# Softmax sums from ScalarE's accumulator, leaky ReLU in one pass, and a rewritten instruction order in a four-layer graph network

### What is the reference?

```python
def _gat(inp, adj_mask, W, a):              # layer 0, twice (the first time with no mask)
    h = jnp.matmul(inp, W)
    e = leaky_relu(f1[:, :, None] + f2[:, None, :], 0.2)     # f1, f2: h times the halves of a
    e = jnp.where(adj_mask > 0, e, NEG_INF)
    return elu(einsum('bij,bjf->bif', softmax(e, axis=2), h))
# layer 0: relu(mlp1) -> _gat -> elu + residual -> relu(mlp2) -> _gat -> elu + residual -> relu
# layer 1: four heads of additive attention with leaky ReLU, mask, softmax, elu
# layer 2: four heads of q k / sqrt(64), mask, softmax, times v, output projection
# layer 3: e = leaky_relu((x W1) (x W2)^T), mask, softmax, times (x W3), relu
```

### What does the change do?

ScalarE's parametric ReLU (slope 0.2) now reads the scores from PSUM and writes the leaky ReLU in one pass; VectorE's pass for it is gone, and VectorE takes the row maximum, negated, which is then the exponential's bias. Each exponential writes its row sum through the accumulator output, so VectorE's sums are gone in all four layers. Semaphores that layer 0's two attentions, or layers 1 and 2, shared are split in two, so that the order of the two may differ; one wait is added to `bx_hi`. The last three x loads share semaphores with the first three. `BANK_JOBS` and the call lists of TensorE, ScalarE, VectorE and GpSimd are rewritten; the functions in them do the same work otherwise.

```diff
-                def scaled(u, which):
+                def lrelu(u, which):
...
-                    nc.scalar.activation(at_(u), bank(name, u)[:, 0:T], ACT.Copy, scale=-SLOPE).then_inc(S["a_t_ready"], 1)
+                    nc.scalar.activation(az[u % A_UNITS][:, :], bank(name, u)[:, 0:T], ACT.Prelu, alpha=SLOPE).then_inc(J[name].taken, 1)
                 def exp(u, which):
-                    act.wait_ge(S["a_z_max"], at(u, 2, which))
+                    act.wait_ge(S[f"a{which + 1}_z_max"], at(u, 1, 0))
                     for g in range(G):
                         z = az[u % A_UNITS][:, g * N:(g + 1) * N]
-                        last = nc.scalar.activation(z, z, ACT.Exp, bias=a_max[u % A_UNITS][:, g:g + 1], scale=-1.0)
-                    last.then_inc(S["a_exp"], 1)
+                        last = nc.scalar.activation(z, z, ACT.Exp, bias=a_max[u % A_UNITS][:, g:g + 1], accum_out=a_sum[u % A_UNITS][:, g:g + 1])
+                    last.then_inc(S[f"a{which + 1}_exp"], 1)
...
+                    if l == 1 and 2 <= u < LAST:
+                        act.wait_ge(*full("2y", u - 2))
...
-                def b_scaled(u, g):
+                def b_lrelu(u, g):
...
-                    nc.scalar.activation(bt[bs(u)][:, g, :], bank("1s", u, g)[:, :], ACT.Copy, scale=-SLOPE).then_inc(S["b_t_ready"], 1)
+                    nc.scalar.activation(bz[bs(u)][:, g, :], bank("1s", u, g)[:, :], ACT.Prelu, alpha=SLOPE).then_inc(J["1s"].taken, 1)
...
                         last = nc.scalar.activation(bz[bs(u)][:, g, h * N:(h + 1) * N], src[:, h * N:(h + 1) * N], ACT.Exp,
-                                                    bias=b_max[bs(u)][:, g, h:h + 1], scale=-1.0)
+                                                    bias=b_max[bs(u)][:, g, h:h + 1], scale=1.0 if l == 1 else -1.0,
+                                                    accum_out=b_sum[bs(u)][:, g, h:h + 1])
...
-                def lrelu(u, which):
-                    name = ("s1", "s2")[which]
-                    dve.wait_ge(S["a_t_ready"], at(u, 2, which))
-                    nc.vector.scalar_tensor_tensor(out=az[u % A_UNITS][:, :], in0=bank(name, u)[:, 0:T], scalar=-1.0, in1=at_(u),
-                                                   op0=ALU.mult, op1=ALU.min).then_inc(J[name].taken, 1)
-                    dve.wait_ge(*taken(name, u))
-                    nc.vector.tensor_reduce(a_max[u % A_UNITS][:, :], pairs(az[u % A_UNITS][:, :]), AX, ALU.min).then_inc(S["a_z_max"], 1)
-                def total(u, which):
-                    dve.wait_ge(S["a_exp"], at(u, 2, which))
-                    link(nc.vector.tensor_reduce(a_sum[u % A_UNITS][:, :], pairs(az[u % A_UNITS][:, :]), AX, ALU.add))
-                    nc.vector.reciprocal(a_inv[u % A_UNITS][:, :], a_sum[u % A_UNITS][:, :]).then_inc(S["a_inv_ready"], 1)
+                def less_max(u, which):
+                    dve.wait_ge(*taken(("s1", "s2")[which], u))
+                    nc.vector.tensor_reduce(a_max[u % A_UNITS][:, :], pairs(az[u % A_UNITS][:, :]), AX, ALU.max, negate=True).then_inc(S[f"a{which + 1}_z_max"], 1)
+                def inverse(u, which):
+                    dve.wait_ge(S[f"a{which + 1}_exp"], at(u, 1, 0))
+                    nc.vector.reciprocal(a_inv[u % A_UNITS][:, :], a_sum[u % A_UNITS][:, :]).then_inc(S[f"a{which + 1}_inv_ready"], 1)
...
-                def b_total(u, l, g):
-                    dve.wait_ge(*((S["b_exp"], at(u, G, g)) if l == 1 else taken("2s", u, g)))
-                    link(nc.vector.tensor_reduce(b_sum[bs(u)][:, g, :], four(bz[bs(u)][:, g, :]), AX, ALU.add))
+                def b_inverse(u, l, g):
+                    dve.wait_ge(*((S["b1_exp"], at(u, G, g)) if l == 1 else taken("2s", u, g)))
                     i = nc.vector.reciprocal(b_inv[bs(u)][:, g, :], b_sum[bs(u)][:, g, :])
...
```

Layers 1 and 3 are changed in the same way (`b_lrelu` of VectorE becomes `b_less_max`, `lrelu_c` and `total_c` become `less_max_c` and `inverse_c`). The last unit's end of TensorE's list reads, before and after:

```diff
-                s_l2(7); p_c(5); y_c(5); bp(7, 2, 0); bp(7, 2, 1); x_c(6); v_l2(7); g_c(6); y_l2(7); s_c(6); h_c(6); x_c(7); p_c(6); g_c(7)
-                y_c(6); s_c(7); h_c(7); p_c(7); y_c(7)
+                nodes(7, 2); s_l2(7); s_c(5); bp(7, 2, 0); bp(7, 2, 1); p_c(5); v_l2(7); y_c(5); y_l2(7); x_c(6); h_c(6); x_c(7); g_c(6)
+                g_c(7); s_c(6); s_c(7); h_c(7); p_c(6); p_c(7); y_c(6); y_c(7)
```

More of the change, by code:

```diff
@@ L237, in cpt @@
             return c1[cs(u)][:, 0, :]
[L240 to L245, removed]
+        names = ("a_var a_rstd axn_ready a_hi_ready m1_hi m1_ready out1_hi m2_hi m2_ready a1_z_max a2_z_max a1_exp a2_exp "
+                 "a1_inv_ready a2_inv_ready a1_norm a2_norm a1_e1 a2_e1 a1_e2 a2_e2 a1_u a2_u a1_f a2_f out1_split b1_var b2_var "
+                 "b1_rstd b2_rstd b1_xn_ready b2_xn_ready b1_hi_ready b2_hi_ready b1_z_max b2_z_max b1_exp b1_inv_ready "
+                 "b2_inv_ready b1_norm b2_norm f_hi rows_act rows_ready x1_less_1 b_e b_full x_bias 2v_hi c_var c_rstd cxn_ready "
+                 "c_hi_ready c_whole c_z_max c_exp c_inv_ready c_norm row_done").split()
         S = {n: sem("s_" + n) for n in names}
-        x_loaded = [sem(f"x{u}_loaded") for u in range(UNITS)]
+        x_loaded = [sem(f"x{u}_loaded") for u in range(UNITS - 3)]
+        x_loaded += [x_loaded[u] for u in range(3)]
+        X_LOADED = [16] * (UNITS - 3) + [32] * 3
         out_stored, consts_loaded, ident_ready = sem("out_stored"), sem("consts_loaded"), sem("ident_ready")
@@ L285, in taken, with elu_step @@
             return J[name].taken, at(u, J[name].n, k)
+        def elu_step(name, u, k):
+            return (S["a1_" + name], at(u, 2, k)) if k < 2 else (S["a2_" + name], at(u, 1, 0))
         def bank(name, u, k=0):
@@ L490, in p @@
                     psum = claim(name, u)
-                    pe.wait_ge(S["a_norm"], at(u, 2, which))
+                    pe.wait_ge(S[f"a{which + 1}_norm"], at(u, 1, 0))
                     transposes(psum, [az[u % A_UNITS][:, g * N:(g + 1) * N] for g in range(G)]).then_inc(J[name].full, 1)
@@ L681, in _ @@
[L681 to L688, removed]
@@ new lines, in _ @@
+                nodes(1, 1); nodes(0, 2); p(2, 1); p(3, 0); qk(0, "2k"); s_l1(1, 0); v2(2); s_l2(0); s_l1(1, 1); h1(4, 0); h1(4, 1)
+                bp(1, 1, 0); y0(2); bp(1, 1, 1); bp(0, 2, 0); v1(3, 0); v1(3, 1); m1(5, 0); v_l1(1); bp(0, 2, 1); f1(4); m2(3, 0); v_l2(0)
+                m2(3, 1); s1(4); m1(5, 1); y_l2(0); bx(2, 1); bx(1, 2); xt(6); h2(3); f2(3); f_l1(2); nodes(2, 1); qk(1, "2k"); s2(3)
+                qk(1, "2q"); s_l1(2, 0); s_l1(2, 1); nodes(1, 2); p(3, 1); x_c(0); p(4, 0); s_l2(1); v2(3); v1(4, 0); v1(4, 1); f1(5)
@@ new lines, in _ @@
+                h1(5, 0); s1(5); y0(3); bp(2, 1, 0); bp(2, 1, 1); m1(6, 0); v_l1(2); m2(4, 0); bp(1, 2, 0); xt(7); bp(1, 2, 1); h1(5, 1)
+                v_l2(1); m2(4, 1); bx(3, 1); p(5, 0); bx(2, 2); y_l2(1); f2(4); v1(5, 0); qk(2, "2q"); nodes(3, 1); f_l1(3); s2(4)
+                nodes(2, 2); h2(4); qk(2, "2k"); s_l1(3, 0); p(4, 1); s_l1(3, 1); m1(6, 1); s_l2(2); v2(4); h_c(0); m2(5, 0); g_c(0)
+                v1(5, 1); bp(2, 2, 0); bp(3, 1, 0); bp(2, 2, 1); bp(3, 1, 1); y0(4); s_c(0); v_l2(2); v_l1(3); f1(6); y_l2(2); m1(7, 0)
@@ L830, in b_exp @@
                         last = nc.scalar.activation(bz[bs(u)][:, g, h * N:(h + 1) * N], src[:, h * N:(h + 1) * N], ACT.Exp,
-                                                    bias=b_max[bs(u)][:, g, h:h + 1], scale=-1.0)
-                    last.then_inc(S["b_exp"] if l == 1 else J["2s"].taken, 1)
+                                                    bias=b_max[bs(u)][:, g, h:h + 1], scale=1.0 if l == 1 else -1.0,
+                                                    accum_out=b_sum[bs(u)][:, g, h:h + 1])
+                    last.then_inc(S[f"b{l}_exp"] if l == 1 else J["2s"].taken, 1)
                 def b_pt(u, l, g):
@@ L881, in exp_c @@
                         z = cz(u)[:, g * N:(g + 1) * N]
-                        last = nc.scalar.activation(z, z, ACT.Exp, bias=c_max[cs(u)][:, g:g + 1], scale=-1.0)
+                        last = nc.scalar.activation(z, z, ACT.Exp, bias=c_max[cs(u)][:, g:g + 1], accum_out=c_sum[cs(u)][:, g:g + 1])
                     last.then_inc(S["c_exp"], 1)
@@ L887, in pt_c @@
                     nc.scalar.activation(cpt(u), bank("3p", u)[:, 0:T], ACT.Copy).then_inc(J["3p"].taken, 1)
-                weight_hi(0, 0); xt_hi(0); m1(0, 0); m1_hi(0, 0); m1(0, 1); xt_hi(1); m1_hi(0, 1); weight_hi(0, 1); m1(1, 0)
-                weight_hi(0, 2); rows(0, 0); m1_hi(1, 0); weight_hi(0, 3); m1(1, 1); scaled(0, 0); m1_hi(1, 1); exp(0, 0); h1(0, 0)
-                h1(0, 1); pt(0, 0); rows(1, 0); e1(0, 0); e1(0, 1); weight_hi(0, 4); e2(0, 0); weight_hi(0, 5); e2(0, 1); weight_hi(0, 6)
@@ L892, in _ @@
-                weight_hi(0, 7); out1_hi(0, 0); out1_hi(0, 1); weight_hi(0, 8); weight_hi(0, 9); h1(1, 0); h1(1, 1); m2(0); m2_hi(0)
-                xt_hi(2); rows(0, 1); h2(0); scaled(0, 1); scaled(1, 0); exp(0, 1); exp(1, 0); m1(2, 0); m1(2, 1); pt(0, 1); m1_hi(2, 0)
```

(107 more changed lines are left out.)

203 lines of the change are left out of this document (83 added, 120 removed), and 47 rows, old and new, of the table BANK_JOBS.

### Where does the old version spend its time?

One profiled execution on the slowest core, in us unless ns is written; L12 is line 12 of the kernel. 1 busy time (PEld: TensorE's weight loads), 2 busy tenths in 40 slices (PEclk: granted clock), 3 DMA queues, 4 the chain that ended last, 5 costly groups with the idle time before them and its releaser, 6 DMA issues.

```text
span 388.2 us, 7403 instructions; the slowest of 8 cores (382.1 to 388.2 us)
## 1 busy us (share of the span) xinstructions
PE 359.3 (93%) x2704; PEld 325.4 (84%) x2704; DVE 297.5 (77%) x721; ACT 263.5 (68%) x612; POOL 113.6 (29%) x153
## 2 busy tenths in 40 slices
...
DMA packets 12114, 11.03 MB, mean 28 GB/s; under 512 B 2992, under 2 KB 10800, under 8 KB 12080
## 3 DMA queue, kind: packets, MB, share of 16 engines
...
## 4 chain that ended last, share of the span: by engine, by line
PE 57%; DVE 24%; ACT 8%; issue 5%; POOL 3%; DMA 2%; POOLq 0%; SPq 0%; DVEq 0%
PE bank L397 12%; PE bank L398 11%; PE bank L399 11%; PE bank L408 5%; DVE o L1061 3%; PE bank L443 2%; PE bank L612 2%; DMA bz_even<-in_w_mlp 2%; PE bank L422 2%; DVE a_in_hi_float L1060 2%; POOL b_rs L1265 2%; PE bank L423 2%; PE bank L674 2%; DVE b_st L1008 2%; PE bank L590 1%
## 5 line engine op out<-in xcount | busy, mean ns | idle before, releaser
L1278 POOL TENSOR_TENSOR az<-az,a_inv 128x256 f32<-128x256 f32 x16 | 10.2, 639 | 61.3 <-DVE a_inv L1054 61.2
L397 PE MATMUL bank<-fc_w_hi,a_mid_hi 128*128 128x512 f32 x64 | 26.1, 408 | 0.0
L398 PE MATMUL bank<-fc_w_lo,a_mid_hi 128*128 128x512 f32 x64 | 25.0, 391 | 0.0
L399 PE MATMUL bank<-fc_w_hi,a_mid_lo 128*128 128x512 f32 x64 | 25.0, 391 | 0.0
L1263 POOL TENSOR_TENSOR b_ve<-b_mv,eps_t 128x2 f32<-128x2 f32 x16 | 4.5, 282 | 64.5 <-DVE b_mv L1012 64.5
L1289 POOL TENSOR_TENSOR bz_even<-bz_even,b_inv 128x512 f32<-128x512 f32 x16 | 17.4, 1092 | 18.0 <-DVE b_inv L1140 10.5
L397 PE MATMUL bank<-a_in_hi,mlp_w_hi 128*128 128x256 f32 x64 | 19.8, 309 | 3.0 <-DVE a_in_lo L1035 3.0
L1289 POOL TENSOR_TENSOR bz_odd<-bz_odd,b_inv 128x512 f32<-128x512 f32 x12 | 13.1, 1101 | 31.3 <-DVE b_inv L1144 15.8
L729 ACT ACTIVATE o<-bank,mlp_b 128x256 f32<-128x256 f32 x32 | 13.5, 482 | 8.9 <-PE bank L399 8.7
L398 PE MATMUL bank<-a_in_lo,mlp_w_hi 128*128 128x256 f32 x64 | 19.4, 302 | 0.0
L399 PE MATMUL bank<-a_in_hi,mlp_w_lo 128*128 128x256 f32 x64 | 19.3, 302 | 0.0
...
## 6 DMA issues: line engine op xcount, KB each, us to landing
...
```

Source lines behind the costliest of these rows:

```text
L397: nc.tensor.matmul(psum, lhs[0], rhs[0], start=start, stop=False)
L398: nc.tensor.matmul(psum, lhs[0], rhs[1], start=False, stop=False)
L399: return nc.tensor.matmul(psum, lhs[1], rhs[0], start=False, stop=stop)
L1278: nc.gpsimd.tensor_tensor(z, z, spread(a_inv[u % A_UNITS][:, :]), ALU.mult).then_inc(S["a_norm"], 1)
```

### What were the times without the change?

| | |
|---|---|
| time, median of 3 runs | 388.49 us (388.37 to 388.52) |
| profiled execution, its own time | 390.26 us |
| span of its slowest core, core 1 | 388.2 us (the others from 382.1) |
| TensorE matmul busy | 359.3 us (93%), 2704 matmuls |
| VectorE busy | 297.5 us (77%), 721 instructions |
| ScalarE busy | 263.5 us (68%), 612 instructions |
| GpSimd busy | 113.6 us (29%), 153 instructions |
| chain that ended last | TensorE 57%, VectorE 24%, ScalarE 8%, GpSimd 3%, DMA 2% |

### What was expected?

TensorE was taken to bound the kernel for most of its run. From 388.5 us, 2 us came off in the middle, 2 at the end and 0.5 for the new order, giving 384.0 us, range 377 to 390.5.

### Did it help?

The edit saved 2.7% of the run time.

The changed kernel takes 378.52 us against 388.5 us: ratio 0.9734, 95% interval 0.9681 to 0.9787, so 10 us faster. The profiled execution took 378.79 us, its slowest core 377.0 us. One execution of the changed kernel took 425.89 us, with four cores at a granted TensorE clock of 0.80 to 0.84; it and executions like it among the experiments are left out of the ratios.

What follows compares the result with a forecast made beforehand.

Steps and rivals of the forecast that it cites:

- Direction and range: Whole kernel: 384.0 us, range 377 to 390.5; chances: faster 0.70, within 0.2% 0.08, slower 0.22.
- The order, put at 0.5 us and as a term of its own: Rewritten call order: units fill each other's gaps differently, given half a microsecond of gain.
- Two microseconds from shorter chains at the end, two from the middle: End: softmax hops of 4.2 us go, accumulators return about half; middle: about 2 of TensorE's 9 idle us back.
- TensorE's 359.3 busy microseconds as nearly a floor: TensorE, whole run: matmuls, weight loads and transposes stay, so only part of 29 us of idle time can be won.
- What the operations cost: VectorE loses 52 us of sums and leaky passes; ScalarE gains 18 us, 0.1 us for each of 176 exponentials.
- The rival, about 392 us: Sums of 0.2 us or more load ScalarE over 35 us, TensorE waits for exponentials; slower overall had chance 0.22.

### Why the gain was twice what was predicted

The main cause of the 10 us is the pair of operations and order. With the new operations in the old order the kernel took 388.25 us, with the new order and the old operations 398.65 us, with both 378.52 us, from 388.5 us. TensorE's idle time between 60 and 300 us goes the same way: 5.50 us before, 7.49 with the new operations alone, 9.62 with the new order alone, 1.64 with both. Neither part has the gain in it; 20 us lie between the new order with the operations it was written for and the same order without them.

**Direction and range: right.** 384.0 us in a range of 377 to 390.5 was forecast, 378.5 came. The gain was put at 4.5 us and is 10. That the direction came right rests on the part that was hardly counted: without the new order the operations would have left the time as it was.

**The order, put at 0.5 us and as a term of its own: the step that failed.** The prediction added up what the operations take off each chain and gave the new order half a microsecond on top. A sum of that kind supposes that each part has its value in either surrounding. The operations were put at 4 us and alone gave nothing: in the old order the one-pass leaky ReLU gave 2.5 us and the accumulators cost 2.9. With the new operations in place the new order was worth 9.7 us (388.25 to 378.52), and without them it cost 10. In the new order, putting back the sums cost 5.9 us and putting back the leaky pass 8.3 us.

**Two microseconds from shorter chains at the end, two from the middle: sizes off, both ways.** TensorE's idle time after 300 us fell by 1.3 us only (18.16 to 16.83); that the shorter chains did this was not tried apart. The larger part came from the middle, 60 to 300 us: idle 5.50 to 1.64 us, so 3.9, with 1875 matmuls in it instead of 1818. In the profiled executions the first 60 us gave another 1.9 us on core 1, for which the prediction had no term; most of that belongs to one core, as the other seven were idle for 3.62 to 3.86 us there before and all eight for 3.15 to 3.39 us after.

**TensorE's 359.3 busy microseconds as nearly a floor: wrong.** They were taken as what the matmuls need. The same 2704 matmuls were busy for 355.1 us after, and for 363.3 us with the new order and the old operations, so 4.1 us of the gain on core 1 are a term that was put at nothing. The row holds more than work. In a full stretch a 256-column matmul is recorded 0.28 us long and the next one starts 0.12 us later:

```profile
200.16 0.28 PE L396 MATMUL bank<-a_mid_hi,mlp_w_lo 128*128 128x256 f32 x1
200.28 0.28 PE L394 MATMUL bank<-a_mid_hi,mlp_w_hi 128*128 128x256 f32 x1
200.40 0.28 PE L395 MATMUL bank<-a_mid_lo,mlp_w_hi 128*128 128x256 f32 x1
```

A gap shorter than the remaining 0.16 us therefore leaves no idle time. Matmuls at the lower clock lengthen the row too (0.41 us recorded for 256 columns at a granted clock of 0.50): by the mean granted clock of core 1 the span lost (1 - 0.972) x 388.2 = 10.9 us before and (1 - 0.977) x 377.0 = 8.7 us after, so by this estimate at most 2.2 of the 4.1 us are the clock. Cores with the same mean clock differ by nearly as much: 359.29 us on core 1 before and 355.94 us on core 0 after, both at 0.972, so 3.4 us less with no change of the mean clock. That these are gaps too short to show as idle time is likely, but no view counts them. The Trainium skill's page "Trainium Kernel Development and Optimization", in its section "Performance Expectations", calls matmul busy time "a bad metric for how close a kernel is to roofline, because matmuls are pipelined" and counts the busy share of weight loads among the good ones. The trace agrees as far as it goes: weight loads stayed at 325.4 and 324.8 us while their share rose from 84% to 86%.

**What the operations cost: about right.** ScalarE was to gain 18 us for 176 sums and gained 13.3, or 0.08 us a sum where 0.1 was the estimate; an exponential with its accumulator read takes 0.38 us, against about 0.3 us for one of four in a row without. VectorE was to lose 52 us and lost 46.

**The rival, about 392 us: its condition did not come.** It said that if a sum costs 0.2 us or more, TensorE waits for exponentials in the rewritten order. A sum cost 0.08 us, and ScalarE has 4% of the chain that ended last in the changed kernel. A slower kernel with ScalarE in the way does exist, but in the old order: with accumulators alone there it took 391.47 us, and ScalarE had 26% of that chain. That this is close to 392 is chance. The same sums at about the same cost lost 2.9 us in the old order and gained 5.9 in the new one, so their cost alone does not decide. What the lists put between an exponential and the engine that waits for it is the likely reason: with both operations in the old order VectorE waited 38.2 us ahead of the reciprocals of layers 0 to 2, after the change 18.7 us. ScalarE's old list, for instance, has layer 2's exponentials of unit 2 before layer 1's of unit 3, the new one the other way round, which the split semaphores permit. Which of these moves holds the gain stays open: lists and banks of different versions were not mixed, and the split semaphores were not run apart from the order.
